# Second-layer experts: routing weights multiplied from SBUF instead of spread into PSUM by a matrix product

## The chip, the cores and the metric

One core of one Trainium2 chip runs the whole program once. The time is the device time of that core in microseconds (us). TensorE (PE), VectorE (DVE), ScalarE (ACT) and GpSimd (POOL) each run their own instruction stream and meet through semaphores; SyncE (SP) issues the DMAs.

## The reference, cut to what matters

The model has two layers. Each adds attention and a mixture of experts to the normalised input; the change lies in the experts of the second layer:

```python
router_logits = x_flat @ gate_w.T                      # 1024 tokens, 8 experts
top_w, sel = jax.lax.top_k(router_logits, 2)
top_w = jax.nn.softmax(top_w, axis=-1)
tw = jnp.zeros((n, E)).at[tok_ids, sel].add(top_w)     # one weight per token and expert
g = jnp.einsum('nd,efd->enf', x_flat, gate_proj)       # d = 256, f = 176
u = jnp.einsum('nd,efd->enf', x_flat, up_proj)
h = silu(g) * u
eo = jnp.einsum('enf,edf->end', h, down_proj)
out = jnp.einsum('end,ne->nd', eo, tw)
```

The 8 experts' hidden rows are laid end to end: 8 x 176 = 1408 = 11 chunks of 128. The routing weight is applied to h before the down projection.

## The kernel before

**The loop of the second layer's experts** runs over 11 chunks c (FC) of 128 hidden rows and, in each, over two halves x of 512 tokens; a step is n = 2c + x. Hidden rows lie on the partitions, tokens on the free axis. Each fp32 product is made of three products of split operands (high by high, high by low, low by high). A step has these parts:

- TensorE: `gate_step` and `up_step`, 6 products each of 128x512 (`projection`, L1607), into bank 0 or 3 (gate) and bank 1 (up). Then `weights`, one product (L1634) of a 16-row table `pick` with the turned routing weights `wT` into bank 2: it puts, on every hidden row, the weights of the expert that the row belongs to. Then `back` (L1655), 12 products of 128x256 of the step before, added up in banks 4 to 7. The order in the loop is gate_up(2c), weights(2c), back(2c-1), gate_up(2c+1), weights(2c+1), back(2c).
- ScalarE: `silu` of the gate (L1681), then `hid_hi`, the high part of the hidden tile (L1698).
- VectorE: `hidden`: prod = up x silu (L1763, one input in PSUM), then hid = prod x spread weights (L1768, one input in PSUM: bank 2). Once per chunk it copies 128 columns of the expert table into `pick` (L1754).
- GpSimd: `hid_lo`, the low part of the hidden tile (L1569), which `back` waits for; and `split_chunk`, the high and low parts (L1553, L1556) of the next chunk's GATE, UP and DOWN matrices. Its order is fixed by hand: hid_lo(2c), split GATE (c+1), split UP (c+1), hid_lo(2c+1), split DOWN (c+1). A split waits until its old matrix is used up, and DOWN's last user is back(2c+1). So in the order of time GpSimd does, after back(2c-1) ends: split DOWN (c), hid_lo(2c), split GATE (c+1), split UP (c+1), hid_lo(2c+1).
- SyncE: the chunk's three matrices (L1534, 128 KB each), each issued when the one before it in the buffer has been split.

**Ahead of the loop**: the router's result is split into high and low parts on VectorE (`w_split`, L1747, L1749), turned by 8 transposes (`mix1_turn_weights`, L1641) and copied to `wT` by ScalarE (L1690). After the attention output has been added to X (L1505), TensorE clears banks 4 to 7 (L1661), does weights(0), gate_up(1), weights(1) and back(0), and enters the loop. gate_up(0) was done earlier.

**After it**: VectorE adds banks 4 to 7 to X (L1781), SyncE stores (L1813).

In VectorE's stream and SyncE's the loop is a hardware loop (`Fori`), as in the others.

Of the kernel before, what the change touches and what calls it, by code (L numbers as in the profile page):

```python
# [43 lines left out]
def program(nc, a):  # L44
    with ExitStack() as ctx:
# [1456 lines left out]
        def mix_added(dve, r):  # L1502
# [12 lines left out]
        L1d = layout(farena, FWORDS, skip=(2048 + 1536 + 1024 + 136 + 16 + 512 + 2048 + 1024 + 1024 + 544 + 2048,),  # L1515
                     pick=(FC, P), logit=(NT, 16), found=(NT, 8), wanted=(NT, 8), left=(NT, 16), w=(NT, E1), total=(NT,),
                     gates=(2, HEADS1), inv_att=(STEPS, QT, HM))

        D1 = layout(farena, FWORDS, silu=(2, SEQ), prod=(2, SEQ), hid=(2, SEQ))
        M1 = layout(rarena, M0_END, chunk_hi=(3, KC * P), chunk_lo=(3, KC * P), router_hi=(KC, E1),  # L1520
                    router_lo=(KC, E1), pick=(P,), w_split=(NT, 2 * E1), wT=(TOKENS,), hid_hi=(2, SEQ), hid_lo=(2, SEQ))
        (s_m1_raw, s_m1_tmp, s_m1_router, s_logit1, s_lg, s_route1, s_ex1, s_exd1, s_split1, s_wT1_ps, s_wT1, s_pick2, s_gate1,
         s_up1, s_silu1, s_prod1, s_hid1, s_hid1_hi, s_hid1_lo, s_back1) = (sem(n) for n in (
             "s_m1_raw s_m1_tmp s_m1_router s_logit1 s_lg s_route1 s_ex1 s_exd1 s_split1 s_wT1_ps s_wT1 s_pick2 s_gate1 "
             "s_up1 s_silu1 s_prod1 s_hid1 s_hid1_hi s_hid1_lo s_back1").split())
# [11 lines left out]
        def mix1_first_loads(sp):  # L1537
            sp.wait_ge(s_rope, 2 * CHUNKS)
            sp.wait_ge(s_mem_ps, STEPS)
            sp.dma_start(L1d["pick"][0:2 * E1, :, :], a["m1_pick"]).then_inc(s_m1_raw, 16)  # L1540
            for k in range(3):
                chunk_load(sp, k, 0, first=True)

        def mix1_loads(sp):
            with sp.Fori(1, FC) as c:
                for k in range(3):
                    chunk_load(sp, k, c)

        def split_chunk(pool, k, c, used, first=False):
# [79 lines left out]

        def weights(n, x, c, first=False):  # L1630
            nc.tensor.wait_ge(s_pick2, c + 1)
            if not (first and x == 0):
                nc.tensor.wait_ge(s_hid1, n)
            nc.tensor.matmul(bank[2][:, :], M1["pick"][0:2 * E1, :], M1["wT"][0:2 * E1, x * SEQ:(x + 1) * SEQ],  # L1634
                             start=True, stop=True).then_inc(s_ex1, 1)

        def mix1_turn_weights(pe):
            pe.wait_ge(s_split1, 2)
            pe.wait_ge(s_mix_a, NT)
            for t in range(NT):  # L1640
                mm = nc.tensor.transpose(bank[2 if t < 4 else 3][0:2 * E1, (t % 4) * P:(t % 4 + 1) * P],  # L1641
                                         f(M1["w_split"][:, t, :]), ident[:, :])
                if t % 4 == 3:
                    mm.then_inc(s_wT1_ps, 1)

        def mix1_tensor(pe):
# [13 lines left out]
            for r in range(4):  # L1660
                nc.tensor.matmul(bank[4 + r][:, :], zeros_bf[:, 0:P], zeros_bf[:, 0:SEQ], start=True, stop=False,  # L1661
                                 skip_group_check=True)
            pe.wait_ge(s_wT1, 2)
            weights(0, 0, 0, first=True)
            gate_up(1, 1, 0, first=True)
            weights(1, 1, 0, first=True)
            back(0, 0, 0)
            with pe.Fori(1, FC) as c:
                gate_up(2 * c, 0, c)
                weights(2 * c, 0, c)  # L1670
                back(2 * c - 1, 1, c - 1)
                gate_up(2 * c + 1, 1, c)
                weights(2 * c + 1, 1, c)
                back(2 * c, 0, c)
# [62 lines left out]
        def mix1_route(dve):  # L1737

            logit, left, w, total = (L1d[n] for n in ("logit", "left", "w", "total"))
            route1(dve, nc.vector.tensor_tensor(left[:, :, 0:E1], left[:, :, 0:E1], logit[:, :, 0:E1], ALU.not_equal))  # L1740
            dve.wait_ge(s_exd1, 2)
            route1(dve, nc.vector.tensor_tensor(w, w, left[:, :, 0:E1], ALU.mult))
            route1(dve, nc.vector.tensor_reduce(total, w, X_AXIS, ALU.add))
            route1(dve, nc.vector.reciprocal(total, total))
            route1(dve, nc.vector.tensor_tensor(w, w, total.rearrange("p (t o) -> p t o", o=1)
                                                .broadcast_to((P, NT, E1)), ALU.mult))
            nc.vector.tensor_copy(M1["w_split"][:, :, 0:E1], w).then_inc(s_split1, 1)  # L1747
            dve.wait_ge(s_split1, 1)
# [286 lines left out]
```

## Time and profile before

| | us |
|---|---|
| median of 3 runs | 776.34 (775.33 to 776.6) |
| the profiled execution | 775.5 |
| its span, first to last instruction | 773.7 |
| the last loop, first to last `hid_lo` of even steps | 668.7 to 764.2 |
| mean granted TensorE clock over the span | 0.957 |

Times in a row count from the first instruction of the span; the 1.8 us by which the execution is longer lie around the span. L12 is line 12 of the kernel. PEld is TensorE's weight load, which overlaps its products. "<-" in brackets names what ended the idle time before an instruction; "issue" is a wait for nothing that the profile shows. Durations of a group of products (x12) run from the first start to the last end.

### The profile page before, as it was taken

How to read it: one execution, taken by the hardware profiler on the slowest of the kernel's cores; microseconds unless marked ns; L12 is line 12 of the kernel's file. 1: busy time of each engine (PE TensorE's matmuls, PEld its weight loads, DVE VectorE, ACT ScalarE, POOL GpSimd, SP SyncE). 2: the span in 40 equal slices, each digit the busy share in tenths (PEclk: the TensorE clock that was granted, in tenths of full speed). 3: DMA queues.
4: the chain of work that ended last, by engine and by line, in shares of the span. 5: the costliest groups of instructions: out<-in, count | busy, mean ns of one | idle time of the engine just before them, and what ended most of it. 6: DMA issues, size and time to landing. Idle time of an engine off the chain costs nothing.

```text
span 773.7 us, 12908 instructions
## 1 busy us (share of the span) xinstructions
PE 712.4 (92%) x3844; PEld 547.6 (71%) x3844; DVE 476.3 (62%) x1181; ACT 371.9 (48%) x770; POOL 319.6 (41%) x403
## 2 busy tenths in 40 slices
PE   3989999999999999998989996889989887999996
PEld 2778888888888888888776665765333326677775
DVE  5567576675767576674657755985687736333333
ACT  2566465564646565562445641722666681222221
POOL 5556572467326562441423260812000002366664
PEclk9999999999999999998999997975899998999999
DMA  6101010011003000000021100252243000011111
GB/s 215 42 14 40 17 55 1 15 31 54 14 1 117 2 0 0 0 1 0 1 94 44 52 21 1 36 98 56 42 69 57 2 21 1 14 41 41 41 41 61
DMA packets 20132, 28.09 MB, mean 36 GB/s; under 512 B 5440, under 2 KB 12352, under 8 KB 20048
## 3 DMA queue, kind: packets, MB, share of 16 engines
q1 hardware_dynamic: 20080, 27.50, 13.5%
q8 instruction: 19, 0.31, 0.2%
q14 instruction: 33, 0.27, 0.1%
HBM read 20.08 MB, written 1.05 MB: 27 GB/s over the span
## 4 chain that ended last, share of the span: by engine, by line
PE 67%; DVE 13%; issue 11%; ACT 6%; DMA 1%; POOL 1%; SPq 0%; ACTq 0%; POOLq 0%; DVEq 0%
PE bank L332 12%; PE bank L1607 7%; PE bank L1655 4%; PE bank L679 4%; PE bank L1283 3%; PE bank L1303 3%; PE bank L294 3%; DVE farena L1381 3%; PE bank L263 3%; DVE bank L406 2%; ACT rarena L384 2%; PE bank L280 2%; PE bank L1271 2%; PE bank L282 2%; PE bank L281 2%
## 5 line engine op out<-in xcount | busy, mean ns | idle before, releaser
L499 POOL TENSOR_TENSOR farena<-farena,small 128x128 f32<-128x128 f32 (+3 forms) x128 | 91.4, 720 | 173.1 <-DVE small L427 170.7
L361 ACT ACTIVATE farena<-bank,small 128x128 f32<-128x128 f32 (+3 forms) x128 | 67.7, 529 | 109.4 <-DVE small L406 108.6
L1381 DVE TENSOR_REDUCE farena<-bank 128x1 f32<-128x512 f32 x128 | 80.3, 684 | 26.8 <-PE bank L1283 26.8
L332 PE MATMUL bank<-xnT_hi,rarena 128*128 128x512 f32 x256 | 83.9, 410 | 1.5 <-DVE xnT_lo L125 1.4
L1354 ACT ACTIVATE farena<-bank 128x1024 f32<-128x1024 f32 x64 | 62.6, 1021 | 35.6 <-PE bank L1271 35.4
L354 ACT ACTIVATE rarena<-bank 128x512 fp32r<-128x512 f32 (+3 forms) x128 | 55.7, 435 | 41.5 <-PE bank L294 41.2
L413 DVE TENSOR_TENSOR rarena<-bank,rarena 128x512 fp32r<-128x512 f32 (+3 forms) x128 | 62.1, 486 | 4.7 <-ACT rarena L354 4.2
L406 DVE CUSTOM_DVE_ANT_0 bank<-bank,mask 128x128 f32<-128x128 f32 (+3 forms) x128 | 62.9, 491 | 2.8 <-PE bank L310 1.9
L438 DVE SCALAR_TENSOR_TENSOR rarena<-bank,small,rarena 128x512 fp32r<-128x512 f32 x64 | 47.6, 744 | 22.6 <-ACT rarena L384 22.6
L294 PE MATMUL bank<-ident,farena 128*128 128x128 f32 x320 | 56.6, 275 | 0.0
L1763 DVE TENSOR_TENSOR farena<-bank,farena 128x512 f32<-128x512 f32 x22 | 15.2, 691 | 64.2 <-PE bank L1607 64.2
L308 PE MATMUL bank<-rarena 128*128 128x128 f32 (+3 forms) x128 | 50.2, 392 | 3.0 <-DVE rarena L438 3.0
L332 PEld LDWEIGHTS bank<-xnT_hi,rarena 128*128 128x128 f32 x256 | 46.8, 194 | 8.3 <-DVE xnT_lo L125 1.8
L1607 PE MATMUL bank<-xnT_hi,rarena 128*128 128x512 f32 x176 | 52.4, 399 | 0.0
L1283 PE MATMUL bank<-rarena 48*128 48x512 f32 x128 | 45.1, 504 | 7.9 <-DVE farena L1381 5.7
L263 PE MATMUL bank<-rarena 128*128 128x512 f32 (+3 forms) x128 | 43.8, 342 | 9.1 <-issue 5.9
L427 DVE RECIPROCAL small<-small 128x1 f32<-128x1 f32 x128 | 20.6, 161 | 47.2 <-ACT farena L361 47.2
L294 PEld LDWEIGHTS bank<-ident,farena 128*128 128x128 f32 x320 | 41.5, 143 | 9.1 <-issue 0.6
L384 ACT ACTIVATE rarena<-bank,small 128x512 fp32r<-128x512 f32 x64 | 43.9, 685 | 8.5 <-PE bank L332 8.4
L1473 POOL TENSOR_TENSOR farena<-farena 128x512 f32<-128x512 f32 x4 | 4.3, 1100 | 103.3 <-DVE farena L1464 103.3
L1553 POOL TENSOR_TENSOR rarena<-farena,scale 128x256 fp32r<-128x256 f32 x33 | 20.2, 611 | 55.7 <-PE bank L1655 28.5
L310 PE MATMUL bank<-rarena 128*128 128x128 f32 (+3 forms) x128 | 41.7, 326 | 0.0
(218 smaller groups left out, 1852.3 us busy)
## 6 DMA issues: line engine op xcount, KB each, us to landing
rarena<-rarena SPq DMA_DIRECT2D x96, 64.0 KB, 2.3
farena<-in_m_chunk SPq DMA_DIRECT2D x33, 128.0 KB, 2.0
farena<-in_w_qk SPq DMA_DIRECT2D x16, 256.0 KB, 2.6
farena<-in_m_expert SPq DMA_DIRECT2D x16, 192.0 KB, 2.4
farena<-in_w_v SPq DMA_DIRECT2D x4, 512.0 KB, 3.2
farena<-in_w_o SPq DMA_DIRECT2D x4, 512.0 KB, 3.2
X<-in_x SPq DMA_DIRECT2D x2, 512.0 KB, 4.4
out_x<-X SPq DMA_DIRECT2D x4, 256.0 KB, 2.5
```

Of the source, the lines that this page charges most:

```text
L263: nc.tensor.matmul(out, v_hi[:, b, kt, hs], pT_hi[:, n, 0:w], start=(kt == 0), stop=False)
L294: mm = nc.tensor.transpose(pT_bank[i % 2][:, (q - i) * P:(q - i + 1) * P], prob[:, uu % 4, tri(q) + i * P:tri(q) + (i + 1) * P], ident[:, :])
L332: mm = nc.tensor.matmul(out, lhs, rhs, start=(m == 0), stop=(m == len(terms) - 1))
L361: nc.scalar.activation(prob[:, uu % 4, tri(i):tri(i) + w], score_bank[i % 2][:, 0:w], ACT.Exp, bias=neg_max[:, i:i + 1], scale=-1.0, accum ...
L384: nc.scalar.activation(out, proj_bank[n % 2][:, :], ACT.Identity, bias=bias).then_inc(s_proj_hi, 1)
L406: nc.vector.tensor_tensor_reduce(out=scores, in0=scores, in1=mask[:, SEQ - (i + 1) * P:SEQ], scale=-1.0, scalar=-ABSENT, op0=ALU.add, op1= ...
L413: nc.vector.tensor_tensor(pT_lo[:, i % 2, 0:w], pT_bank[i % 2][:, 0:w], f(pT_hi[:, i % 2, 0:w]), ALU.subtract).then_inc(s_pT_lo, 1)
L499: nc.gpsimd.tensor_tensor(p, p, row_inv[:, uu % 2, i:i + 1].broadcast_to((P, (i + 1) * P)), ALU.mult).then_inc(s_prob, 1)
L1283: nc.tensor.matmul(turn_bank("score", 2 * x + j)[:, :], pairs[rows, g % PAIR_RING, 0, i * P:(i + 1) * P], pairs[rows, g % PAIR_RING, 1, :] ...
L1354: nc.scalar.activation(L1p["pT"][:, t % PROB_RING, :, :], turned_bank[t % 2], ACT.Exp, scale=DH1 ** -0.5).then_inc(s_prob1, 1)
L1381: nc.vector.tensor_reduce(L1b["row_max"][:, q % 2, i, 2 * (n // QT % 2) + j:2 * (n // QT % 2) + j + 1], turn_bank("score", 2 * n + j), X_AXIS,
L1607: mm = nc.tensor.matmul(out, w[:, k, c * P:(c + 1) * P], v[:, c, half], start=(m == 0), stop=(m == 2 * KC + 1))
```

## The change

The routing weights are no longer split, and no product spreads them. They are turned (8 rows instead of 16), copied to `wT`, now plain fp32 in another arena, written by a DMA to a DRAM tensor `routed1` of 8 x 1024, and read back by DMAs whose source is one row of it, repeated over as many partitions as the chunk has rows of that expert. So a chunk's weights become a 128 x 1024 tile (512 KB); there are three such buffers, in the arena `rarena` behind the loop's own tiles, and 18 reading DMAs in all (11 chunks, 7 of which hold rows of two experts). VectorE's second product of a step reads this tile, so both of its inputs lie in SBUF. The copy `pick`, the table `m1_pick` with its DMA and the split `w_split` go. VectorE's loop and SyncE's are written out chunk by chunk instead of as hardware loops.

```diff
         def mix1_first_loads(sp):
             sp.wait_ge(s_rope, 2 * CHUNKS)
             sp.wait_ge(s_mem_ps, STEPS)
-            sp.dma_start(L1d["pick"][0:2 * E1, :, :], a["m1_pick"]).then_inc(s_m1_raw, 16)
             for k in range(3):
                 chunk_load(sp, k, 0, first=True)
 
+        def weights_load(sp, c):
+            if c >= 3:
+                sp.wait_ge(s_hid1, 2 * (c - 2))
+            for e, low, high in weight_parts(c):
+                sp.dma_start(weights1[low:high, c % 3, :],
+                             routed1[e:e + 1, :].broadcast_to((high - low, TOKENS))).then_inc(s_weights1[c % 3], 16)
+
         def mix1_loads(sp):
-            with sp.Fori(1, FC) as c:
+            for k in range(3):
+                chunk_load(sp, k, 1)
+            sp.wait_ge(s_wT1, 2)
+            sp.dma_start(routed1, L1d["wT"][0:E1, :]).then_inc(s_routed1, 16)
+            sp.wait_ge(s_routed1, 16)
+            for c in range(3):
+                weights_load(sp, c)
+            for c in range(2, FC):
                 for k in range(3):
                     chunk_load(sp, k, c)
+                if c + 1 < FC:
+                    weights_load(sp, c + 1)
...
             if not first:
                 nc.tensor.wait_ge(s_silu1, n - 1)
+            elif x:
+                nc.tensor.wait_ge(s_wT1, 2)
             projection(bank[3 if x else 0][:, :], GATE, x).then_inc(s_gate1, 1)
...
-        def weights(n, x, c, first=False):
-            nc.tensor.wait_ge(s_pick2, c + 1)
-            if not (first and x == 0):
-                nc.tensor.wait_ge(s_hid1, n)
-            nc.tensor.matmul(bank[2][:, :], M1["pick"][0:2 * E1, :], M1["wT"][0:2 * E1, x * SEQ:(x + 1) * SEQ],
-                             start=True, stop=True).then_inc(s_ex1, 1)
...
-            pe.wait_ge(s_wT1, 2)
-            weights(0, 0, 0, first=True)
             gate_up(1, 1, 0, first=True)
-            weights(1, 1, 0, first=True)
             back(0, 0, 0)
             with pe.Fori(1, FC) as c:
                 gate_up(2 * c, 0, c)
-                weights(2 * c, 0, c)
                 back(2 * c - 1, 1, c - 1)
                 gate_up(2 * c + 1, 1, c)
-                weights(2 * c + 1, 1, c)
                 back(2 * c, 0, c)
...
-            route1(dve, nc.vector.tensor_tensor(w, w, total.rearrange("p (t o) -> p t o", o=1)
-                                                .broadcast_to((P, NT, E1)), ALU.mult))
-            nc.vector.tensor_copy(M1["w_split"][:, :, 0:E1], w).then_inc(s_split1, 1)
-            dve.wait_ge(s_split1, 1)
-            nc.vector.tensor_tensor(M1["w_split"][:, :, E1:2 * E1], w, f(M1["w_split"][:, :, 0:E1]),
-                                    ALU.subtract).then_inc(s_split1, 1)
+            nc.vector.tensor_tensor(w, w, total.rearrange("p (t o) -> p t o", o=1)
+                                    .broadcast_to((P, NT, E1)), ALU.mult).then_inc(s_split1, 1)
...
                 nc.vector.tensor_tensor(D1["prod"][:, x, :], bank[1][:, :], D1["silu"][:, x, :], ALU.mult).then_inc(s_prod1, 1)
-                dve.wait_ge(s_ex1, n + 1)
                 dve.wait_ge(s_prod1, n + 1)
+                dve.wait_ge(s_weights1[n // 2 % 3], weights_loaded(n // 2))
                 if not first:
                     dve.wait_ge(s_hid1_lo, n - 1)
-                nc.vector.tensor_tensor(D1["hid"][:, x, :], bank[2][:, :], D1["prod"][:, x, :], ALU.mult).then_inc(s_hid1, 1)
+                nc.vector.tensor_tensor(D1["hid"][:, x, :], weights1[:, n // 2 % 3, x * SEQ:(x + 1) * SEQ],
+                                        D1["prod"][:, x, :], ALU.mult).then_inc(s_hid1, 1)
...
-            with dve.Fori(1, FC) as c:
-                pick(c)
+            for c in range(1, FC):
                 hidden(2 * c, 0)
                 hidden(2 * c + 1, 1)
```

## Rows read from the trace of the kernel before

**Rows 1.** The page, part 1: busy time, share of the span, instructions.

```profile
PE 712.4 (92%) x3844; PEld 547.6 (71%) x3844; DVE 476.3 (62%) x1181; ACT 371.9 (48%) x770; POOL 319.6 (41%) x403
```

**Rows 2.** Busy time, granted clock and DMA of one stretch of the last loop.

```profile
720.00:740.00 20.00, 20.00 (x105) 15.69 (x103) 6.64 (x10) 5.34 (x9) 13.30 (x17) 1.00 0.16 46
```

**Rows 3.** The chain of waits: start, duration, what ran, near the end.

```profile
694.42 2.73 PE bank L1607 x12
...
762.87 1.29 POOL rarena L1569
```

**Rows 4.** The timeline of one turn of the last loop: start, duration, engine, instruction, idle before.

```profile
692.57 0.69 DVE L1763 TENSOR_TENSOR farena<-bank,farena 128x512 f32<-128x512 f32 x1 [2.86 <-PE bank L1607]
...
692.73 1.70 PE L1655 MATMUL bank<-rarena 128*128 128x256 f32 x12
693.35 0.69 DVE L1768 TENSOR_TENSOR farena<-bank,farena 128x512 f32<-128x512 f32 x1
...
694.26 0.63 PE L1607 MATMUL bank<-xnT_hi,rarena 128*128 128x512 f32 x2
...
694.57 0.61 POOL L1553 TENSOR_TENSOR rarena<-farena,scale 128x256 fp32r<-128x256 f32 x1 [2.88 <-PE bank L1655]
...
695.95 1.29 POOL L1569 TENSOR_TENSOR rarena<-farena,rarena 128x512 fp32r<-128x512 f32 x1
...
697.09 0.49 PE L1634 MATMUL bank<-rarena 16*128 16x512 f32 x1
697.21 0.61 POOL L1553 TENSOR_TENSOR rarena<-farena,scale 128x256 fp32r<-128x256 f32 x1
...
697.50 1.70 PE L1655 MATMUL bank<-rarena 128*128 128x256 f32 x12
697.89 0.74 POOL L1556 TENSOR_TENSOR rarena<-farena,rarena 128x256 fp32r<-128x256 f32 x1
...
699.04 0.63 PE L1607 MATMUL bank<-xnT_hi,rarena 128*128 128x512 f32 x2
...
699.97 1.30 POOL L1569 TENSOR_TENSOR rarena<-farena,rarena 128x512 fp32r<-128x512 f32 x1
```

**Rows 5.** The timeline of VectorE, then of GpSimd, in an earlier stage.

```profile
491.14 0.67 DVE L1010 TENSOR_TENSOR rarena<-farena,rarena 128x512 fp32r<-128x512 f32 x1
491.74 1.77 DVE L1151 SCALAR_TENSOR_TENSOR farena<-farena 128x512 f32<-128x512 f32 x1
...
486.91 1.30 POOL L1010 TENSOR_TENSOR rarena<-farena,rarena 128x512 fp32r<-128x512 f32 x1
...
491.30 1.67 POOL L1002 TENSOR_TENSOR farena<-farena 128x512 f32<-128x512 f32 x1 [1.83 <-DVE farena L1136]
492.93 1.75 POOL L1010 TENSOR_TENSOR rarena<-farena,rarena 128x512 fp32r<-128x512 f32 x1
```

**Rows 6.** The timeline ahead of the last loop: SyncE's DMAs, then the engines.

```profile
625.59 1.39 SPq L1534 DMA_DIRECT2D farena<-in_m_chunk  x3
...
658.58 1.05 ACT L1690 ACTIVATE rarena<-bank 16x512 fp32r<-16x512 f32 x2
...
664.12 0.49 PE L1634 MATMUL bank<-rarena 16*128 16x512 f32 x1
...
666.23 0.60 ACT L1681 ACTIVATE farena<-bank 128x512 f32<-128x512 f32 x1 [6.61 <-PE bank L1607]
...
666.73 0.63 ACT L1698 ACTIVATE rarena<-farena 128x512 fp32r<-128x512 f32 x1
...
667.43 1.26 POOL L1569 TENSOR_TENSOR rarena<-farena,rarena 128x512 fp32r<-128x512 f32 x1 [23.32 <-ACT rarena L1698]
...
668.75 1.70 PE L1655 MATMUL bank<-rarena 128*128 128x256 f32 x12 [0.75 <-POOL rarena L1569]
```

**Rows 7.** The page, part 6: DMA issues, KB each, us to landing.

```profile
farena<-in_m_chunk SPq DMA_DIRECT2D x33, 128.0 KB, 2.0
...
farena<-in_w_o SPq DMA_DIRECT2D x4, 512.0 KB, 3.2
X<-in_x SPq DMA_DIRECT2D x2, 512.0 KB, 4.4
out_x<-X SPq DMA_DIRECT2D x4, 256.0 KB, 2.5
```

More of the change, by code:

```diff
@@ L1515, in program, with weight_parts, weights_loaded @@
         L1d = layout(farena, FWORDS, skip=(2048 + 1536 + 1024 + 136 + 16 + 512 + 2048 + 1024 + 1024 + 544 + 2048,),
-                     pick=(FC, P), logit=(NT, 16), found=(NT, 8), wanted=(NT, 8), left=(NT, 16), w=(NT, E1), total=(NT,),
-                     gates=(2, HEADS1), inv_att=(STEPS, QT, HM))
+                     logit=(NT, 16), found=(NT, 8), wanted=(NT, 8), left=(NT, 16), w=(NT, E1), total=(NT,),
+                     gates=(2, HEADS1), inv_att=(STEPS, QT, HM), wT=(TOKENS,))
         D1 = layout(farena, FWORDS, silu=(2, SEQ), prod=(2, SEQ), hid=(2, SEQ))
         M1 = layout(rarena, M0_END, chunk_hi=(3, KC * P), chunk_lo=(3, KC * P), router_hi=(KC, E1),
-                    router_lo=(KC, E1), pick=(P,), w_split=(NT, 2 * E1), wT=(TOKENS,), hid_hi=(2, SEQ), hid_lo=(2, SEQ))
-        (s_m1_raw, s_m1_tmp, s_m1_router, s_logit1, s_lg, s_route1, s_ex1, s_exd1, s_split1, s_wT1_ps, s_wT1, s_pick2, s_gate1,
+                    router_lo=(KC, E1), hid_hi=(2, SEQ), hid_lo=(2, SEQ))
+        weights1 = f(layout(rarena, M0_END + 3 * TOKENS, skip=(M0_END,), weights=(3, TOKENS))["weights"])
+        routed1 = nc.dram_tensor("routed1", [E1, TOKENS], F32).ap()
+        s_routed1 = sem("s_routed1")
+        s_weights1 = [sem(f"s_weights1_{k}") for k in range(3)]
+        def weight_parts(c):
+            first, last = P * c // F1, (P * c + P - 1) // F1
+            return [(e, max(0, F1 * e - P * c), min(P, F1 * (e + 1) - P * c)) for e in range(first, last + 1)]
+        def weights_loaded(c):
+            return 16 * sum(len(weight_parts(k)) for k in range(c % 3, c + 1, 3))
+        (s_m1_tmp, s_m1_router, s_logit1, s_lg, s_route1, s_exd1, s_split1, s_wT1_ps, s_wT1, s_gate1,
          s_up1, s_silu1, s_prod1, s_hid1, s_hid1_hi, s_hid1_lo, s_back1) = (sem(n) for n in (
-             "s_m1_raw s_m1_tmp s_m1_router s_logit1 s_lg s_route1 s_ex1 s_exd1 s_split1 s_wT1_ps s_wT1 s_pick2 s_gate1 "
+             "s_m1_tmp s_m1_router s_logit1 s_lg s_route1 s_exd1 s_split1 s_wT1_ps s_wT1 s_gate1 "
              "s_up1 s_silu1 s_prod1 s_hid1 s_hid1_hi s_hid1_lo s_back1").split())
@@ L1628, in gate_up @@
             up_step(n, x, c, first)
-        def weights(n, x, c, first=False):
-            nc.tensor.wait_ge(s_pick2, c + 1)
-            if not (first and x == 0):
-                nc.tensor.wait_ge(s_hid1, n)
-            nc.tensor.matmul(bank[2][:, :], M1["pick"][0:2 * E1, :], M1["wT"][0:2 * E1, x * SEQ:(x + 1) * SEQ],
-                             start=True, stop=True).then_inc(s_ex1, 1)
         def mix1_turn_weights(pe):
-            pe.wait_ge(s_split1, 2)
+            pe.wait_ge(s_split1, 1)
             pe.wait_ge(s_mix_a, NT)
             for t in range(NT):
-                mm = nc.tensor.transpose(bank[2 if t < 4 else 3][0:2 * E1, (t % 4) * P:(t % 4 + 1) * P],
-                                         f(M1["w_split"][:, t, :]), ident[:, :])
+                mm = nc.tensor.transpose(bank[2 if t < 4 else 3][0:E1, (t % 4) * P:(t % 4 + 1) * P],
+                                         L1d["w"][:, t, :], ident[:, :])
                 if t % 4 == 3:
@@ L1689, in mix1_weights_out @@
                 act.wait_ge(s_wT1_ps, x + 1)
-                nc.scalar.activation(M1["wT"][0:2 * E1, x * SEQ:(x + 1) * SEQ], bank[2 + x][0:2 * E1, :],
+                nc.scalar.activation(L1d["wT"][0:E1, x * SEQ:(x + 1) * SEQ], bank[2 + x][0:E1, :],
                                      ACT.Identity).then_inc(s_wT1, 1)
@@ L2013 @@
     }
-    expert_of = np.repeat(np.eye(E1, dtype=np.float32), F1, 1).reshape(E1, FC, P)
     gate = get("L1_ffn_gate_proj").reshape(FC, P, KC, P).transpose(3, 0, 2, 1)
@@ L2020 @@
         "m1_router": rows(get("L1_ffn_gate_w").T),
-        "m1_pick": np.tile(expert_of, (2, 1, 1)),
         "m1_chunk": np.stack([gate.reshape(P, FC, KC * P), up.reshape(P, FC, KC * P), down], 2),
```

6 lines of the change are left out of this document (removed).

## The prediction

> **What bounds the kernel now.** I read the page's busy shares first. TensorE is busy 92% of the span, GpSimd 41% [rows 1]. That average says nothing of the stage that is changed, so the second view is one stretch of that stage: 20 us in which TensorE shows no idle time at all, at a granted clock of 1.00 (its upper level, 2.4 GHz), with GpSimd busy 13.3 us and the DMA engines at 0.16 [rows 2]. The chain of waits agrees: from 668.75 on it stays on TensorE, 2.73 us for the 12 products of gate and up in each step [rows 3]. The end of the kernel hangs on this loop, and a loop bound by TensorE seems to give back whatever is taken from it.
>
> The third view, the timeline of one turn (two steps), shows why it does not. I measure from T, the end of hid_lo of the even step (697.24 in this turn). TensorE starts back(2c-1) at 692.73, gate(2c+1) 1.53 later, the spreading product 2.83 after that (2.73 of products and 0.10 of hand-over), and back(2c) 0.41 later, at 697.50 [rows 4]. Twice 4.77 is 9.54; the ten turns from the first even hid_lo (ends 668.69, [rows 6]) to the last (ends 764.16, [rows 3]) took 95.47, 9.55 each. GpSimd has a chain of its own: back(2c-1) starts at 692.73, and once it is through, split DOWN starts at 694.57 and hid_lo(2c) ends at 697.24 [rows 4], so **T is always 4.51 after the start of back(2c-1)**. back(2c) can follow 0.06 behind T (668.69 to 668.75, [rows 6]); now it follows 0.26 behind. So TensorE is only 0.20 ahead of GpSimd's limit in one of the two steps.
>
> **The change part by part.**
>
> *The spreading products.* 22 go, each worth 0.41 on TensorE (start to start, [rows 4]; the hand-over of 0.10 between products and back stays). On the odd-to-even side only 0.20 can be had, since back(2c) then waits for hid_lo. Without anything else, a turn is: back(2c) at T+0.06, gate at T+1.59, up at T+2.96, back(2c+1) at T+4.42 (hid_lo(2c+1) ends at T+4.03, in time), and the next T 4.51 later: 8.93 instead of 9.55.
>
> *VectorE's second product now has both inputs in SBUF.* The trace of before has no such product beside these splits; an earlier stage has the like. There a two-input VectorE product of the same shape took 0.67 alone, but the one after it 1.77, because a GpSimd product was running: it ends 0.54 after that product's end at 492.97. And GpSimd's products, 1.30 undisturbed, took 1.67 and 1.75 [rows 5]. So the two engines take turns, and each VectorE product that gets in between costs GpSimd 0.37 to 0.45. In the loop, prod of the odd step starts at 697.25, 4.52 after back(2c-1), and hid 0.78 later, at T+0.79: in the middle of GpSimd's L1556 for GATE (T+0.65 to T+1.39) [rows 4]. It will wait to T+1.39, run, and push the UP split by up to 0.45. I take 0.45, as that GpSimd product too was queued back to back behind another. Bounds: 0 (no collision at all) and 0.67 (the whole product). VectorE's own delay is covered: hid ends at about T+2.0, hid_hi 0.63 later, and hid_lo(2c+1) starts at T+3.2. The even hid (693.35 to 694.03) ends 0.13 before split DOWN, which moves to 694.16 with back(2c-1) 0.41 earlier: no collision there.
>
> The Trainium skill (page "SBUF — State Buffer", "Who interferes with whom") speaks against this change: a VectorE instruction with two SBUF inputs and a GpSimd instruction that reads SBUF shut each other out, and the second to start "fully blocks until the first finishes". The rows agree that they exclude each other; a delay of a full instruction (0.67) is what I keep as the upper bound, as the rows show 0.45.
>
> *What the delay does.* The UP split ended at T+2.77 (hid_lo starts at 699.97, with 0.04 of overlap [rows 4]); now T+3.22. TensorE wants to start up(2c+2) at T+2.96, so it now waits to T+3.28: a new wait on GpSimd. back(2c+1) follows 1.37+0.10 later at T+4.75, behind hid_lo(2c+1) (T+4.48), and the next T at T+9.26. **A turn of 9.26 instead of 9.55: 0.29 saved, 2.9 in ten turns**; 6.2 without the collision (8.93), 0.6 with 0.67 of it (9.48).
>
> *Ahead of the loop.* gate(1) starts where weights(0) did, 664.12: 0.42 earlier. silu(1), hid_hi(0) (now 666.73) and hid_lo(0) follow 0.42 earlier, if hid(0) has its tile by then. hid_hi(0) would start at 666.31, hid takes 0.67, so the tile must be there by 665.5. wT is out at 659.63; SyncE has been free since 625.6 but for chunk loads that are waiting [rows 6]. Writing 32 KB to DRAM: 2.5 as the output's DMA, 512 KB back: 3.2 as w_o, the same shape of destination [rows 7], and two semaphore steps of 0.06: 665.45. Just in time, so 0.4 saved. The other row of that size, at the kernel's start, is 4.4 [rows 7]: then hid_lo(0) is 1.1 later. A lower bound is 2.0, the chunk's 128 KB [rows 7], which gains nothing more.
>
> *At no cost.* The other DMAs: a tile of 512 KB per turn beside 384 KB of matrices takes the DMA share from 0.16 to some 0.4 [rows 2]; on SyncE it is issued right behind the DOWN matrix, and the next GATE matrix, issued some 2.7 us later, is needed more than 6 us after that. If that cover is gone, GpSimd's split waits (third rival). The wait on s_hid1 in front of it is fulfilled long before (chunk c-2), so nothing is queued behind it. Written-out loops: waits and products as before, on two engines that idle most of a turn; a fetch stall of up to 1 us would be hidden but in the odd step. `pick` and its table, the two split instructions: VectorE and DMA are idle there. The transposes keep their number. After the last T nothing shifts: prod of the last step stays 4.52 behind its back, as T does 4.51.
>
> **Sum.** 2.9 + 0.4 = 3.3 off. Against the profiled execution (775.5) that is 772.2; the median of the three runs stands 0.84 above it, and I give the forecast against the median: 776.34 - 3.3 = **773.0**. About 0.2% (1.6 us) is what a measurement of this kernel can tell from no change.
>
> **The rivals.**
>
> 1. *No collision*: the chip lets both read, or VectorE's product falls into a gap. Then a turn takes 8.93 and 6.2 + 0.4 come off: 769.7. For it: only products of 512 columns back to back are seen to collide, and these splits are half as long. Against it: all of [rows 5]. Chance 0.14.
> 2. *TensorE alone decides*: all 22 products at 0.41, 9.0 off, 767.3. It needs GpSimd's 4.51 to shrink, and nothing in the change does that. Chance 0.04.
> 3. *The broadcast read is slow* (one DRAM row of 4 KB read 128 times; no row shows that at this size): **slower**. The place is SyncE's queue ahead of the loop. With L for a tile, the first lands at 662.25+L and costs L-3.3; three tiles are issued together, and the GATE matrix of chunk 2 lands behind them at about 664.25+3L where GpSimd wants it at 674.23+L: 2L-10.0 more. Both together eat the 3.3 at L = 5.5; with L = 8 the kernel takes 776.3 - 3.3 + 10.7 = 783.7. For it: the pattern is new, and tiles queue. Against it: 3.2 and 4.4 for the same bytes [rows 7]. Chance 0.12.
> 4. *A fuller hold or a late first tile*: 0.67 per turn leaves 0.6 + 0.4 off (775.3); a tile of 4.4 takes 1.1 (774.1 with my turn, 776.4 with both). Chance 0.12.
>
> **How the numbers follow.** The forecast has 0.58. The range goes from rival 1 (769.7) to both halves of rival 4 (776.4), rounded to 769.5 and 776.5; it leaves out rivals 2 and 3 and a few hundredths of error around. Faster by over 0.2% (below 774.8): nine tenths of the forecast, rivals 1 and 2, a sixth of rival 4: 0.72. Within 0.2%: most of rival 4 and the rest of the forecast: 0.15. Slower: rival 3 and a hundredth: 0.13.
>
> **What would show it.** Right: TensorE's start-to-start of even backs about 9.26; between gate and up of the even step a wait of some 0.3 for GpSimd's L1556; before back(2c) one for hid_lo; odd hid products of about 1.2 us, even ones 0.67; one L1553 per chunk about 1.05 instead of 0.61. Rival 1: all hid products at 0.67 and a turn of 8.93. Rival 3: VectorE's hid waits for a DMA, landings above 5.5. The forecast is wrong if the turn is above 9.4 or below 9.1, or if back(0) starts after 668.8.

## The result and the profile after

The changed kernel took 771.45 us in the median of 4 runs (770.7 to 772.1) against 776.47 for the kernel before: ratio 0.9941, 95% interval 0.9926 to 0.9956. The profiled execution took 772.1 with a span of 770.3. Over more executions (e1) the ratio was **0.9953, 0.9940 to 0.9967: 3.6 us less, with 2.6 to 4.7 as the interval**. The medians of e1 are 4.4 apart, also inside it. The forecast was 3.3.

The timeline of one turn of the loop in the kernel after, the answer to [rows 4]. L1637 is gate and up, L1680 back, L1583 and L1586 the two parts of a split, L1599 hid_lo, L1774 prod, L1779 hid:

```profile
692.09 1.61 PE L1680 MATMUL bank<-rarena 128*128 128x256 f32 x12
...
693.07 0.69 DVE L1779 TENSOR_TENSOR farena<-rarena,farena 128x512 f32<-128x512 f32 x1
...
693.85 0.61 POOL L1583 TENSOR_TENSOR rarena<-farena,scale 128x256 fp32r<-128x256 f32 x1 [2.05 <-PE bank L1680]
...
695.24 1.29 POOL L1599 TENSOR_TENSOR rarena<-farena,rarena 128x512 fp32r<-128x512 f32 x1
...
696.49 0.62 POOL L1583 TENSOR_TENSOR rarena<-farena,scale 128x256 fp32r<-128x256 f32 x1
696.55 0.69 DVE L1774 TENSOR_TENSOR farena<-bank,farena 128x512 f32<-128x512 f32 x1 [2.79 <-PE bank L1637]
...
696.59 1.69 PE L1680 MATMUL bank<-rarena 128*128 128x256 f32 x12
697.19 0.74 POOL L1586 TENSOR_TENSOR rarena<-farena,rarena 128x256 fp32r<-128x256 f32 x1
697.28 1.20 DVE L1779 TENSOR_TENSOR farena<-rarena,farena 128x512 f32<-128x512 f32 x1
697.88 1.06 POOL L1583 TENSOR_TENSOR rarena<-farena,scale 128x256 fp32r<-128x256 f32 x1
...
699.02 0.73 POOL L1586 TENSOR_TENSOR rarena<-farena,rarena 128x256 fp32r<-128x256 f32 x1
...
699.81 0.30 PEld L1637 LDWEIGHTS bank<-xnT_hi,rarena 128*128 128x128 f32 x2 [0.53 <-POOL rarena L1586]
...
701.08 1.01 PEld L1680 LDWEIGHTS bank<-rarena 128*128 128x128 f32 x7
701.31 0.87 PE L1680 MATMUL bank<-rarena 128*128 128x256 f32 x6
```

hid_lo(2c) ends at 696.53: this is T. The odd hid starts at T+0.75, in the middle of L1586 for GATE (697.19 to 697.93), and takes 1.20 instead of 0.69; the even hid, alone, takes 0.69. prod, which has one input in PSUM, starts at 696.55 beside GpSimd's L1583 for GATE, and neither is lengthened (0.69 and 0.62). Behind the odd hid, GpSimd's L1583 for UP takes 1.06 instead of 0.61. So the UP split ends at 699.75, T+3.22, and TensorE's first weight load of up comes at 699.81, after 0.53 of idle time that the row puts down to GpSimd's L1586. In the steady turns no other product of gate and up waits. back(2c+1) follows at 701.31, T+4.78. (The window that these rows are from ends at 702, so its x6 is a part of the 12 products.)

The chain of waits of the same stretch now goes from GpSimd to TensorE and back in each turn, where it stayed on TensorE before [rows 3]:

```profile
695.26 1.27 POOL rarena L1599
697.88 1.06 POOL rarena L1583
699.81 1.66 PE bank L1637 x6
701.47 1.44 PE bank L1680 x12
...
759.55 1.29 POOL rarena L1599
```

hid_lo, the delayed first product of the UP split, up (x6), back (x12), and through split DOWN to the next hid_lo: a circle through two engines. The last even hid_lo ends at 760.84, the first at 668.84 (row below): 92.0 in ten turns, 9.2 each instead of 9.55. The first turn is a little different in both kernels (9.28, and 9.43 before); the nine behind it are 9.19 each, and were 9.56.

Ahead of the loop, the answer to [rows 6]:

```profile
659.01 1.05 ACT L1710 ACTIVATE farena<-bank 8x512 f32<-8x512 f32 x2
...
660.08 0.34 SPq L1569 DMA_DIRECT2D routed<-farena  x1
...
661.88 2.22 SPq L1562 DMA_DIRECT2D rarena<-routed  x5
...
666.15 0.69 DVE L1779 TENSOR_TENSOR farena<-rarena,farena 128x512 f32<-128x512 f32 x1 [2.01 <-DMA rarena<-routed]
...
666.88 0.63 ACT L1718 ACTIVATE rarena<-farena 128x512 fp32r<-128x512 f32 x1 [0.22 <-DVE farena L1779]
...
667.58 1.26 POOL L1599 TENSOR_TENSOR rarena<-farena,rarena 128x512 fp32r<-128x512 f32 x1 [23.15 <-ACT rarena L1718]
...
668.90 1.69 PE L1680 MATMUL bank<-rarena 128*128 128x256 f32 x12 [1.52 <-POOL rarena L1599]
```

wT is out at 660.06, the write to DRAM is issued at 660.08, the tiles from 661.88 on, and hid(0) starts at 666.15 behind a DMA. From wT to the end of hid_lo(0) it is 8.78, before the change 9.06. Of the issues of DMAs (KB each, us to landing):

```profile
farena<-in_w_o SPq DMA_DIRECT2D x4, 512.0 KB, 3.3
rarena<-routed SPq DMA_DIRECT2D x4, 512.0 KB, 4.1
...
rarena<-routed SPq DMA_DIRECT2D x2, 448.0 KB, 3.6
```

A tile of one piece takes 4.1, more than the 3.3 of w_o, same bytes, and less than rival 3 needed. The pieces of a tile in two parts take between 3.3 and 5.2 (384 KB 5.1, 320 KB 5.2). No hid in the loop waits for a DMA. The two profiled executions add up: 3.5 saved in the ten turns, 0.3 ahead of the loop, 0.1 behind it, and 0.4 lost before wT is out: 3.4, the difference of the spans.

### The profile page after: what moved, and what is told of

Read it like the earlier page. It is cut to its first block, busy times and chain, and to the rows that moved or that the text cites. A ratio compares the mean times of both kernels' runs of the same rounds, so it can differ in the third digit from the quotient of the medians.

```text
span 770.3 us, 12692 instructions
## 1 busy us (share of the span) xinstructions
PE 705.0 (92%) x3819; PEld 544.4 (71%) x3822; DVE 476.4 (62%) x1168; ACT 371.7 (48%) x770; POOL 324.3 (42%) x403
## 4 chain that ended last, share of the span: by engine, by line
PE 47%; issue 19%; POOL 15%; DVE 11%; ACT 4%; DMA 1%; POOLq 1%; SPq 0%; DVEq 0%; ACTq 0%
PE bank L332 7%; PE bank L679 4%; POOL farena L499 4%; PE bank L1303 3%; PE bank L1283 3%; DVE farena L1381 3%; PE bank L1637 2%; POOL rarena L1583 2%; PE bank L1680 2%; PE bank L1271 2%; PE bank L667 2%; PE bank L668 2%; POOL rarena L1599 2%; PE bank L294 2%; DVE bank L406 2%
## 5 line engine op out<-in xcount | busy, mean ns | idle before, releaser
L332 PE MATMUL bank<-xnT_hi,rarena 128*128 128x512 f32 x256 | 83.7, 410 | 1.5 <-DVE xnT_lo L125 1.4
L1637 PE MATMUL bank<-xnT_hi,rarena 128*128 128x512 f32 x176 | 55.5, 408 | 1.2 <-POOL rarena L1586 0.2
L1774 DVE TENSOR_TENSOR farena<-bank,farena 128x512 f32<-128x512 f32 x22 | 15.2, 691 | 60.6 <-PE bank L1637 60.6
L1583 POOL TENSOR_TENSOR rarena<-farena,scale 128x256 fp32r<-128x256 f32 x33 | 24.7, 749 | 47.1 <-DMA farena<-in_m_chunk 26.6
```

Source lines behind the costliest of these rows:

```text
L332: mm = nc.tensor.matmul(out, lhs, rhs, start=(m == 0), stop=(m == len(terms) - 1))
L1637: mm = nc.tensor.matmul(out, w[:, k, c * P:(c + 1) * P], v[:, c, half], start=(m == 0), stop=(m == 2 * KC + 1))
```

## The experiments

"Turn" is T to T, the mean of the nine turns behind the first, "start" is from the end of wT to the end of hid_lo(0). Both are read from one profile for each run. Where the start has the same code (the kernel after, e1, e5, e10), it lies between 8.78 and 9.10: differences of 0.3 in it tell nothing. The ratios are to the kernel before, with their 95% intervals.

| run | edit | turn | start | ratio |
|---|---|---|---|---|
| before | | 9.56 | 9.06 | 1 |
| e1 | after, unaltered | 9.20 | 9.01 | 0.9953 (0.9940 to 0.9967) |
| e2 | hid reads PSUM | 8.80 | 9.14 | 0.9935 (0.9912 to 0.9959) |
| e3 | products kept | 9.80 | 9.15 | 1.0035 (1.0020 to 1.0049) |
| e4 | before, products out | 8.83 | 8.47 | 0.9907 (0.9892 to 0.9922) |
| e5 | after, DOWN in two buffers | 8.54 | 8.89 | 0.9879 (0.9863 to 0.9894) |
| e6 | before, DOWN in two buffers | 9.57 | 9.09 | 0.9996 (0.9985 to 1.0007) |
| e7 | tile x silu first | 9.26 | 9.83 | 0.9962 (0.9948 to 0.9977) |
| e8 | first tile behind two others | 9.21 | 13.27 | 1.0027 (1.0016 to 1.0039) |
| e9 | a second two-SBUF product | 9.50 | 9.17 | 1.0014 (1.0002 to 1.0026) |
| e10 | e5 again | 8.54 | 9.10 | 0.9877 (0.9859 to 0.9894) |
| e11 | e5, first tile in halves | 8.54 | 7.80 | 0.9857 (0.9836 to 0.9878) |

**e1, the same kernel again.**

> The changed kernel once more, unaltered, for a closer ratio. The trace of its first profile explains 3.4 us (a turn of 9.20 instead of 9.55 and 0.3 ahead of the loop), while the medians are 5.0 apart. If the trace tells all of it and the rest is spread between executions, the ratio to the kernel before comes out near 0.9957 (3.4 us); if something outside the last loop changed too, it stays near 0.9936 (5.0 us) and an earlier stage of the profile is shorter.

0.9953, 771.01 us in the median of 12 runs, which lie between 769.9 and 774.2. The 3.4 of the traces lie inside the interval, the 5.0 of the first medians just outside it, and this second profile adds up to 3.8, 3.4 of them in the ten turns: the theory stands, and I put the rest of the 5.0 down to the spread between executions. Part of this spread is on record: eight of the twelve executions have a mean granted clock of 0.957 to 0.962 and took 769.9 to 772.3, the other four have 0.951 to 0.956 and took 771.8 to 774.2. All 18 of the kernel before, measured beside them, have 0.957 or more.

**e2, the collision taken away.**

```diff
-                nc.vector.tensor_tensor(D1["hid"][:, x, :], weights1[:, n // 2 % 3, x * SEQ:(x + 1) * SEQ],
-                                        D1["prod"][:, x, :], ALU.mult).then_inc(s_hid1, 1)
+                nc.vector.tensor_tensor(D1["hid"][:, x, :], bank[2][:, :], D1["prod"][:, x, :], ALU.mult).then_inc(s_hid1, 1)
```

> The changed kernel with VectorE's second product reading the stale contents of bank 2 in PSUM instead of the tile in SBUF; the tiles are still loaded and waited for. Left out: the routing weights. Theory (VectorE's and GpSimd's products shut each other out): without two SBUF inputs the odd product takes 0.69 instead of 1.2, GpSimd's L1583 for UP 0.61 instead of 1.06, TensorE no longer waits between gate and up, and a turn is 8.93 instead of 9.20: 2.7 us less than the changed kernel. Rival (the turn of 9.20 is set by something else, as the tile's DMA traffic or GpSimd's own chain): the turn stays at 9.2 and the time within 0.5 us of the changed kernel.

Groups of instructions in the loop (count, busy us, mean ns), and the windows ahead of it with the granted clock as the third number from the end:

```profile
L1583 POOL TENSOR_TENSOR rarena<-farena,scale 128x256 fp32r<-128x256 f32 x26 | 16.0, 614 | 20.5 <-PE bank L1680 20.5
...
L1779 DVE TENSOR_TENSOR farena<-bank,farena 128x512 f32<-128x512 f32 x18 | 12.4, 692 | 0.6
```

```profile
665.00:670.00 5.00, 3.15 (x19) 2.50 (x18) 2.08 (x3) 1.86 (x3) 2.75 (x4) 0.97 0.68 187
670.00:675.00 5.00, 5.00 (x21) 4.15 (x20) 0.39 (x1) 0.60 (x1) 2.36 (x3) 0.69 0.19 52
675.00:680.00 5.00, 4.87 (x30) 4.03 (x30) 2.18 (x4) 1.23 (x2) 3.76 (x5) 1.00 0.27 82
```

Same tiles, same DMA, same GpSimd work, one input moved to PSUM: L1583 is back at 614 ns, hid at 692, and a turn at 8.80. So the two-SBUF product costs 0.39 a turn (9.19 less 8.80), as the theory had it, and the rival falls. The time shows less of it: the ratio is 0.18% below that of e1, 1.4 us where 2.7 were expected, and the two intervals overlap, so it is the trace that decides here. The profile shows where the rest went, in two places. After TensorE's wait of 1.85 for hid_lo(0), the granted clock fell from 1.00 to 0.69 in 670 to 675, that is towards the lower level of 1.2 GHz, and the first turn took 10.33 instead of 8.80. And after its wait of 1.75 for the last hid_lo, the last back took 2.61, at a clock of 0.73 in 760 to 764, where it takes 1.68 in e1 behind a wait of 1.76:

```profile
761.46 2.61 PE L1680 MATMUL bank<-rarena 128*128 128x256 f32 x12 [1.75 <-POOL rarena L1599]
```

The six executions bear this out: the two with a mean clock of 0.958 and 0.960 took 768.3 and 767.6, 2.9 less than the 770.9 that e1's eight have as their mean; the four at 0.951 to 0.954 took 769.4 to 772.3.

**e3, the products kept.**

```diff
+        def spread(n, x, first=False):
+            if not (first and x == 0):
+                nc.tensor.wait_ge(s_hid1, n)
+            nc.tensor.matmul(bank[2][:, :], xnT_hi[0:2 * E1, 0, 0:P], xnT_hi[0:2 * E1, 0, x * SEQ:(x + 1) * SEQ],
+                             start=True, stop=True)
...
                 gate_up(2 * c, 0, c)
+                spread(2 * c, 0)
                 back(2 * c - 1, 1, c - 1)
                 gate_up(2 * c + 1, 1, c)
+                spread(2 * c + 1, 1)
                 back(2 * c, 0, c)
```

> The changed kernel with 22 products of 16 rows by 128x512 kept on TensorE, into bank 2 that nobody reads: tiles and two-SBUF product as in the change, TensorE's load as before it. Theory: TensorE's 0.41 per step comes back behind the wait for the UP split, so a turn is 9.20 + 0.41 = 9.61 (the other 0.41 falls into the wait for hid_lo): about 0.6 us in the loop and 0.15 ahead of it more than the kernel before, 777.2 against 776.5. Rival (the products were free of charge once the collision is there): 9.2, the changed kernel's time. Rival (a collision costs nothing while TensorE bounds the loop): 9.55 and the time of before.

```profile
694.00 0.49 PE L1665 MATMUL bank<-xnT_hi 16*128 16x512 f32 x1
...
694.42 1.48 PEld L1686 LDWEIGHTS bank<-rarena 128*128 128x128 f32 x12 [0.24 <-issue]
694.42 1.70 PE L1686 MATMUL bank<-rarena 128*128 128x256 f32 x12
...
696.26 0.61 POOL L1583 TENSOR_TENSOR rarena<-farena,scale 128x256 fp32r<-128x256 f32 x1 [2.66 <-PE bank L1686]
...
697.65 1.29 POOL L1599 TENSOR_TENSOR rarena<-farena,rarena 128x512 fp32r<-128x512 f32 x1
```

The change without its gain is slower than the kernel before: ratio 1.0035, 2.7 us where 0.7 were expected. A turn is 9.80, 0.61 more than with the products out, and 0.20 more than I expected. The rows show where. The product starts 1.58 after up (up follows the UP split's end at 692.36 by 0.06), where back starts 1.50 after it without the product; back follows 0.42 behind the product; and split DOWN starts 1.84 after back, where it starts 1.76 after it in the kernel after (692.09 to 693.85, above). So a product in between costs TensorE 0.42 and about 0.1 on either side of it. The rows of the weight loads show one part of this: back's first weights are loaded 0.23 ahead of its first product where back follows up (701.08 and 701.31, above), and together with it where back follows the product (both 694.42).

**e4, the products out of the kernel before.**

```diff
                 gate_up(2 * c, 0, c)
-                weights(2 * c, 0, c)
                 back(2 * c - 1, 1, c - 1)
                 gate_up(2 * c + 1, 1, c)
-                weights(2 * c + 1, 1, c)
                 back(2 * c, 0, c)
```

> The kernel before with the 22 products and the copies of the expert table out, and nothing in their place: the second product reads stale data in bank 2. Left out: the routing weights' part in the loop; no tiles, no DRAM, hardware loops kept. Theory: GpSimd's chain bounds the loop at 8.93 a turn, not TensorE (8.72): 6.2 in the loop and 0.4 ahead of it less than before, 769.9. Rival (TensorE alone bounds): 8.72 a turn, 767.5. Against e2_psum_hid it tells what 5.5 MB of tiles, the trip through DRAM and the written-out loops cost: 0.2 us by my account (the start), over 1 us if they are not hidden.

8.83 a turn and 7.6 us less in the medians (7.2 by the ratio), where 6.6 were expected. GpSimd's circle bounds it, not TensorE alone (e5 shows what that would be: 8.5); before back(2c) TensorE now waits up to 0.2 for hid_lo. Against e2, the turn differs by 0.03 only: neither the tiles' transfers nor the written-out loops cost anything in the loop. The start is 0.67 shorter, more than the 0.3 by which starts of the same code differ: this is about what the trip through DRAM costs. In the medians e2 is 2.0 slower, not 0.2; the two executions of e2 at the higher clock (768.3 and 767.6) took about as long as e4's six (766.8 to 768.3). So what the rest costs is the clock, which did not fall in e4: its executions are all at 0.957 or more.

**e5, e6 and e10: the circle opened.**

```diff
+        def part(half, k, c):
+            if k == DOWN and c % 2:
+                return M1["down2_" + half]
+            return M1["chunk_" + half][:, k, :]
...
-            if not first:
+            if k == DOWN:
+                if c >= 2:
+                    pool.wait_ge(used, 2 * (c - 1))
+            elif not first:
                 pool.wait_ge(used, 2 * c)
```

> The changed kernel with a second pair of tiles for the split DOWN matrix (even chunks in one, odd chunks in the other), so that GpSimd splits DOWN without waiting for the last back of the chunk before; TensorE's and GpSimd's loops are written out for that. Theory: the turn of 9.19 is a circle of TensorE and GpSimd (UP split late by the collision, back(2c+1), DOWN split, hid_lo). Without its DOWN link TensorE alone bounds, the collision stays but is hidden: a turn is twice 1.43 + 2.81 = 8.5, some 7 us less than the changed kernel, 764. Rival (the collision costs TensorE its wait for the UP split whatever the order is): about 9.0 a turn.

> The same edit on the kernel before, products kept. Theory: there TensorE bounds the loop alone with GpSimd 0.20 behind it, so a turn stays at 9.55 and the time within 0.3 us of the kernel before. Rival (GpSimd's circle already cost something, or written-out loops cost or give something by themselves): another turn than 9.55, or more than 1 us of difference.

> e5_down_double once more, unaltered, as the measure for e11 on the same chip: 0.988 of the kernel before.

One window of e5, then the groups of the same kernel that are delayed:

```profile
700.00:720.00 20.00, 19.97 (x113) 17.02 (x112) 6.46 (x9) 5.88 (x10) 16.23 (x19) 1.00 0.40 125
```

```profile
694.48 0.69 DVE L1787 TENSOR_TENSOR farena<-rarena,farena 128x512 f32<-128x512 f32 x1
694.49 1.16 POOL L1591 TENSOR_TENSOR rarena<-farena,scale 128x256 fp32r<-128x256 f32 x1
```

The collision is still there (L1591, the first product of a split, takes 1.16 beside hid), but TensorE is busy 19.97 of 20 us: it is hidden. A turn of 8.54 and a ratio of 0.9879: 5.6 us less than e1. That is 1.1 less than the turns give: from the last T to the end of the span it is 10.6, and 9.5 in the kernel after. Half of it is there because hid_lo now runs ahead of the split and of back (e10, the same kernel, has 10.0), the other half because the last back took 2.24 instead of 1.68, with the clock at 0.74 in 756 to 760. Here VectorE's product and the split start together, and only the split is lengthened, by 0.55. In the kernel before, the same edit does nothing measurable (0.9996): there TensorE bounds the loop, as [rows 4] said. So the second buffer pays only once the products are gone. e10 repeats the ratio, 0.9877, though its profile shows the clock at 0.72 in 666 to 672, after a wait of 1.84 of TensorE for hid_lo(0), and a first turn of 9.85; in e5's profile the wait was 1.64, the clock 1.00 there and the first turn 8.47.

**e7, the collision moved.**

```diff
-                nc.vector.tensor_tensor(D1["prod"][:, x, :], bank[1][:, :], D1["silu"][:, x, :], ALU.mult).then_inc(s_prod1, 1)
+                nc.vector.tensor_tensor(D1["prod"][:, x, :], weights1[:, n // 2 % 3, x * SEQ:(x + 1) * SEQ],
+                                        D1["silu"][:, x, :], ALU.mult).then_inc(s_prod1, 1)
...
+                nc.vector.tensor_tensor(D1["hid"][:, x, :], bank[1][:, :], D1["prod"][:, x, :], ALU.mult).then_inc(s_hid1, 1)
```

> The changed kernel with VectorE's two products of a step exchanged: tile x silu (both in SBUF) as soon as silu is there, then up (PSUM) x that. Theory: the two-SBUF product of the odd step now meets hid_lo(2c), runs right behind it and pushes the GATE split by 0.45 instead of the UP split; GpSimd is back to back from there to the UP split, so TensorE's up waits as long as before and a turn stays at 9.19. Ahead of the loop the tile is followed by two products instead of one, 0.7 later: 0.7 us more than the changed kernel. Rival (a collision costs only what overlaps, and an earlier product misses GpSimd's chain): 8.80 a turn, 3.5 us less.

```profile
695.37 1.29 POOL L1599 TENSOR_TENSOR rarena<-farena,rarena 128x512 fp32r<-128x512 f32 x1
...
695.88 1.32 DVE L1774 TENSOR_TENSOR farena<-rarena,farena 128x512 f32<-128x512 f32 x1 [2.65 <-ACT farena L1701]
...
696.61 1.06 POOL L1583 TENSOR_TENSOR rarena<-farena,scale 128x256 fp32r<-128x256 f32 x1
...
698.62 0.73 PE L1637 MATMUL bank<-xnT_hi,rarena 128*128 128x512 f32 x2 [0.23 <-POOL rarena L1586]
```

For this edit TensorE's up must wait for hid, which now frees bank 1. The product waits out hid_lo (it ends at 696.66, T) and then holds up the GATE split: 1.06 again, another row, and a turn of 9.26. The UP split ends at T+3.22 as before (699.14 and 0.74), but up does not wait for it, against the theory: TensorE now waits ahead of gate, 0.23 for the GATE split, starts gate at T+1.96, and up follows its products without a wait, when the UP split is through. So the collision costs about the same in another place, because TensorE needs the GATE split too. The start is 0.8 longer, 0.7 as forecast. The ratio is 0.0009 above e1's, well inside the intervals: it excludes the rival's 3.5 us less, and says nothing of 0.7.

**e8, a late first tile.**

```diff
-            for c in range(3):
+            for c in (1, 2, 0):
                 weights_load(sp, c)
```

> The changed kernel with the first three tiles issued in the order 1, 2, 0, so that 1 MB goes ahead of the one that VectorE waits for. Theory: the first tile lands just in time, nothing has slack there, and each us by which it lands later is lost: 1 MB at the 150 GB/s of that stretch is 6 us or more, and TensorE's wait lets the granted clock fall for a few us, 1.5 more, as seen in the profile of e2_psum_hid after a wait of 1.85: 6 to 8 us slower than the changed kernel. Rival (the landing is covered by silu(1) and the wait has slack): under 3 us.

```profile
669.35 0.69 DVE L1779 TENSOR_TENSOR farena<-rarena,farena 128x512 f32<-128x512 f32 x1 [6.05 <-DMA rarena<-routed]
...
672.54 2.93 PE L1680 MATMUL bank<-rarena 128*128 128x256 f32 x12 [6.00 <-POOL rarena L1599]
```

```profile
666.00:672.00 6.00, 0.54 (x3) 0.11 (x1) 1.98 (x3) 1.23 (x2) 1.22 (x1) 0.81 0.32 84
672.00:678.00 6.00, 5.46 (x22) 4.92 (x23) 0.00 (x0) 0.52 (x2) 4.31 (x6) 0.62 0.15 44
678.00:684.00 6.00, 5.87 (x35) 4.90 (x34) 2.27 (x4) 1.34 (x3) 3.47 (x5) 1.00 0.17 59
```

hid(0) starts at 669.35, 8.3 after the first tile's issue (4.3 in the kernel after); TensorE waits 6.00, and back(0), 1.7 long elsewhere, takes 2.93 at a granted clock of 0.62. The start is 4.3 longer than in e1 and the first turn 1.3; the ratios are 0.74% apart, 5.7 us, a little under the 6 to 8 expected: two more tiles cost 4.0, not 6. So a later tile is lost one for one, and more: nothing has slack there.

**e9, a second collision.**

```diff
                                         D1["prod"][:, x, :], ALU.mult).then_inc(s_hid1, 1)
+                if x:
+                    nc.vector.tensor_tensor(M1["spare"], f(xnT_hi[:, 0, 0:SEQ]), f(xnT_lo[:, 0, 0:SEQ]), ALU.mult)
```

> The changed kernel with one more VectorE product of 128x512 with both inputs in SBUF (constant data, a result that nobody reads) right behind hid of every odd step; nothing waits for it. Theory: it gets in between GpSimd's two UP products as hid gets in ahead of them, pushes the UP split by another 0.45, and a turn is 9.64 instead of 9.19: 4.5 us slower than the changed kernel. Rival (the first collision's price is a one-time wait, the second hides behind it): within 1 us of the changed kernel.

```profile
698.11 1.19 DVE L1779 TENSOR_TENSOR farena<-rarena,farena 128x512 f32<-128x512 f32 x1
698.72 1.06 POOL L1583 TENSOR_TENSOR rarena<-farena,scale 128x256 fp32r<-128x256 f32 x1
...
699.23 1.10 DVE L1782 TENSOR_TENSOR rarena<-xnT_hi,xnT_lo 128x512 fp32r<-128x512 f32 x1
...
699.85 1.05 POOL L1586 TENSOR_TENSOR rarena<-farena,rarena 128x256 fp32r<-128x256 f32 x1
```

It waits for L1583 and gets in ahead of L1586, which takes 1.05 instead of 0.74. A turn is 9.50, 0.31 more; I had expected 0.45. The price of a collision depends on the GpSimd product that it meets: 0.45 on L1583, 0.31 on L1586, and 0.55 in e5, where both start together. The time is 4.7 us above e1, near the 4.5 forecast, but this is luck: the nine steady turns are 2.7 of it. In the profiles the first turn adds 1.4, at a granted clock of 0.74 in 666 to 672, and the last back 0.8 (2.50 instead of 1.68), again behind a wait of TensorE, 1.76.

**e11, the start.**

```diff
-            for c in range(3):
+            sp.dma_start(weights1[:, 0, 0:SEQ], routed1[0:1, 0:SEQ].broadcast_to((P, SEQ))).then_inc(s_half, 16)
+            sp.dma_start(weights1[:, 0, SEQ:], routed1[0:1, SEQ:].broadcast_to((P, SEQ))).then_inc(s_weights1[0], 16)
+            for c in (1, 2):
                 weights_load(sp, c)
...
-            silu(act, 1, 1, first=True)
             hid_hi(0, 0, first=True)
+            silu(act, 1, 1, first=True)
```

> e5_down_double with the first tile loaded in two halves of 512 tokens, the even step's first, and ScalarE's hid_hi(0) ahead of silu(1). Theory: hid(0) waits for 256 KB instead of 512 KB, about 1 us less (nearest rows: 256 KB in 2.4 to 2.7 us, 512 KB in 3.3 to 4.1), hid_hi(0) no longer waits for silu(1), so hid_lo(0) ends about 1 us earlier, TensorE's wait ahead of the loop shrinks from 1.6 to 0.6, and 1.0 us comes off e5. Rival (five DMAs issued together share the engines, so the half lands no earlier): 0.3 us or less.

```profile
661.51 0.35 SPq L1571 DMA_DIRECT2D rarena<-routed  x1
...
664.78 0.69 DVE L1789 TENSOR_TENSOR farena<-rarena,farena 128x512 f32<-128x512 f32 x1 [1.01 <-DMA rarena<-routed]
...
667.55 1.68 PE L1690 MATMUL bank<-rarena 128*128 128x256 f32 x12 [0.54 <-POOL rarena L1609]
```

hid(0) starts 3.3 after the issue (4.4 in e5), the start is 1.1 to 1.3 shorter than in e5 and e10, and TensorE's wait is 0.54. The median is 764.15 against 765.65 for e10 beside it, but the intervals of the two ratios overlap: the 1.5 us are not settled, the shorter start is. How much the halves and how much the order of ScalarE's two instructions bring was not tried apart. This is the fastest kernel of the study, **1.4% under the kernel before** (0.9857, 0.9836 to 0.9878).

## Why the prediction was right

*What bounds the loop before.* Right. e6 takes GpSimd's link away and nothing changes; e4 takes the products away and the turn stops at 8.83, not at 8.5.

*The collision.* Right, in place and price. I had taken 0.45 from [rows 5], and kept 0.67, a full product, as a bound; L1583 takes 1.06 instead of 0.61. VectorE's product waited for the end of the one running, and GpSimd's next was lengthened behind it. The Trainium skill ("SBUF — State Buffer", "Who interferes with whom") states that a VectorE instruction with two SBUF inputs contends with a GpSimd instruction that reads SBUF. The trace agrees that they hold each other up, and e2 (0.69 and 0.61 with one input in PSUM) shows that it takes two SBUF inputs. A full instruction of delay is not what these rows show: 0.45, 0.31 (e9) and 0.55 (e5) beside a product of 0.69.

*The new wait.* Right: the UP split ends at T+3.22 and up starts at T+3.28, both as worked out.

*The turn.* 9.19 instead of 9.26. The mis-sized term is "T is always 4.51 after the start of back(2c-1)": it is 4.41 to 4.44 once no spreading product stands in front of back, since back's products go by that much faster (e3 has 1.84 again from back to split DOWN, 1.76 without the product). Without the collision I had 8.93 and e2 has 8.80: 0.10 are this term, the other 0.03 lie between T and the odd back (4.39 instead of 4.42). Ten turns saved 3.5, not 2.9.

*The start.* 0.28 in the first profile and 0.05 in e1's, not 0.4. The mis-sized term is the tile: 4.1 by its row, 4.3 from its issue to hid(0), instead of the 3.2 of w_o. The write went faster, though (issue of the write to issue of the first read 1.8, where I had 2.5), so the longer read cost little. hid_hi(0) starts 6.82 behind wT, and 6.50 in e4, where no tile is waited for: 0.3 lost. Of the signs given ahead one came out against the forecast: back(0) was not to start after 668.8, and in the first profile it starts at 668.90. wT was out 0.43 later there than before; counted from wT, back(0) comes at 8.84 and came at 9.12, and in e1 it starts at 668.42. A time from the start of the span was a poor sign. With the turns 0.6 better than forecast and the start up to 0.4 worse, 3.3 were forecast and 3.6 measured: the two misses partly cancel, and the number is closer than its terms.

*At no cost.* Right in the loop: the DMA engines are busy at 0.31 to 0.33, where I had some 0.4, and nothing waits for them; the written-out loops cost nothing that the turn shows (8.80 in e2, 8.83 in e4, which keeps the hardware loops).

*Rivals.* No collision (769.7) and TensorE alone (767.3) are excluded by the rows of hid and of the UP split; the kernels that come near them, e2 and e5, need another edit. The slow broadcast did not come: e8 shows that its place was right, each us of lateness counts, and its price was not: the last of three tiles queued together was there after 8.3, where I had counted three times the time of one (12.3 at 4.1), and the range's upper end of 4.4 for one was enough.

*What I did not have.* The clock. The kernel after makes TensorE wait 1.5 us ahead of the loop where it waited 0.75 [rows 6]; the first profile kept 1.00 there, others fell (last section). The same happens at the end of the kernel. e1's twelve executions suggest that this costs the change 0.8 us on average (their mean is 771.6, that of the eight at the higher clock 770.9); no run isolates it.

## What to carry to other kernels

When a bound engine is relieved, work out the circle through the engine that comes next before counting the gain: here 1.0 a turn was to be had on TensorE (9.55 to 8.5 in e5), and with GpSimd, busy 42% of the span, next in line 0.36 of it came. Moving an operand from PSUM to SBUF can slow a third engine that touches neither: look what GpSimd does at that moment, and whether it is back to back up to something that TensorE waits for. And find the buffer that closes the circle: 2 KB per partition for a second DOWN matrix brought more (5.6 us) than the change itself (3.6).

## What the runs showed of the hardware

- A product on TensorE of another shape (16 rows by 128x512) between up and back costs 0.61 and not 0.42 (e3 against the kernel after): what stands before and behind it takes some 0.1 longer each. Whether the shape matters, or only that something stands there, no run tells.
- The granted clock can fall behind a single short wait. Ahead of the loop TensorE waited 1.52 (kernel after), 1.64 (e5), 1.72 (e1), 1.84 (e10), 1.85 (e2), 1.91 (e9) and 6.00 (e8) for hid_lo(0); in the profiles of the last four the clock stood at 0.72, 0.69, 0.74 and 0.62 in the 5 or 6 us behind it, and the turn that followed was 1.3 to 1.5 longer than its like. In e7 it stayed at 1.00 behind a wait of 1.89 (of up for hid(0)). At the end of the kernel TensorE waits for the last hid_lo: the last back took 1.68 or 1.69 behind waits of 1.73 (kernel after), 1.76 (e1) and 2.12 (e10, e11), and 2.61, 2.50 and 2.24 behind 1.75 (e2), 1.76 (e9) and 2.12 (e5), with the clock at 0.73, 0.74 and 0.74 in the 4 us around it. So the length of the wait alone does not decide. e5 and e10 are the same kernel: this is part of the spread between executions of one kernel.
- A DMA that reads one 4 KB row of DRAM onto 128 partitions took 4.1 us where one that reads 512 KB of different rows took 3.3, in the same profile. The 4.1 is with the next tiles or matrices queued beside it, so how much of the 0.8 is the repeated row is not shown.
- A VectorE product of 128x512 with both inputs in SBUF and GpSimd's products hold each other up: VectorE's takes 1.20 instead of 0.69, GpSimd's next 0.31 to 0.55 more. With one input in PSUM neither is lengthened (e2).
